# A pipeline of eleven bodies: the five in the middle written out instead of looped on the engines

## The chip, the cores and the metric

The kernel runs on one NeuronCore of a Trainium2 chip. The metric is the device time of one execution in microseconds (us), as the median of several runs. Each engine has its own stream of instructions: TensorE (PE: matmuls; PEld is its weight load, which the same sequencer issues), VectorE (DVE), ScalarE (ACT), GpSimd (POOL) and SyncE (SP, which issues DMAs). They meet only at semaphores.

## What is computed

The reference builds 82 tokens for each of 64 samples and runs one transformer layer on them:

```python
h = tokenizer(x)                                  # 4 patch tokens and 1 class token of 256
h = jnp.concatenate([h, txt], axis=1)             # + 77 text tokens: (64, 82, 256)
# attention, 16 heads of 16, on layernorm(h):
q, k = l2norm(q), l2norm(k)
g_dist = jnp.arccos(jnp.clip(einsum('bhsd,bhtd->bhst', q, k), -1 + EPS, 1 - EPS))
attn = (1.0 + g_dist) ** (-3.2)
k_tilde = attn / n_r[..., :, None] / n_c[..., None, :]   # sums over rows and columns
probs = k_tilde / sum(k_tilde, axis=-1)
h = h + (probs @ v) @ w_out.T + b_out
# feed-forward, hidden size 768, on layernorm(h):
h = h + (silu(x @ wg.T) * (x @ wu.T)) @ wd.T
```

## The kernel before

`tokenizer` makes the tokens (the first 166 us of the span) and is not touched. `transformer` works through `NG` = 8 groups of `G` = 8 samples, 656 rows of 256 each. It is a software pipeline written by hand: one call of a `body(it, before, now)` on an engine issues that engine's work for up to four groups at once. The set `now` holds the offsets that have work:

- offset 2: load of group it+2, layer norm, q and k (`moments1`, `normalise`, `turn`, `qk_proj`, `qk_unit`);
- offset 1: v and the scores of group it+1, and the arc cosine and the power of them (`values`, `scores`, `clip`, `logs`, `angle`, `power`);
- offset 0: weighting with v, output projection, residual, second layer norm, gate and up products of group it (`weighted`, `turn_back`, `project`, `residual`, `gate_up`, `sigmoid`, `mlp_unit`);
- offset -1: the down product of group it-1 and the store (`down`, `result`).

So it runs from -2 to 8: eleven bodies. The six at the ends have fewer offsets, or constants that differ, and are written out. The five in the middle (it = 1 to 5) have all four offsets and the same code; each engine runs them in a loop of its own. On an engine the text of a body is the order of its work: nothing is scheduled by a planner. Each body has a front half, a loop over eight steps s (one for each sample of the group), and a back half.

PE's part of the front half is, for each s: `weighted` (line 1358), `scores` (1266), `turn_back` (1368), `turn_o` (1375), `down` (1344) and `values` (1247). After step -1 stands the first `down`, so this is the first thing that PE does in a body. The back half begins with `project` (1386), then `turn` (1280), `qk_proj` (1295), and last the twelve `gate_up` units (1331). ScalarE's order around the front half is: `power` of the body before (992 and 995), then `logs` (945, 946), `out_turned` (1000), `weighted_out` (1007), and at s = 2 `rstd` (936, 938), which needs the moments that VectorE makes of the newly loaded group (`moments1`, 1062 and 1065, at the end of its step 1). VectorE begins a body with `result` of the first `down` (1139), then `weighted_out` (1161), `clip` (1114), `head_out` (1167 to 1173) and `key_mass` (1148, 1151); at s = 6 it runs `normalise` (1099) on the loaded group. GpSimd runs `difference` (889) once for each sample, after that sample's `logs`.

Every wait names a count, such as `pe.wait_ge(hid_ready, UNITS * (it - 1) + HK)`. Where `it` is a Python number this is a constant; where it is the loop's register the engine's sequencer works the count out first. Waits for PSUM banks go through `claim` (lines 797 to 812), which looks up the last reader of the bank in a list of jobs and waits for the same kind of count. The loop itself is line 824; its branch is reported under that line.

Of the kernel before, what the change touches and what calls it, by code (L numbers as in the profile page):

```python
# [40 lines left out]
NG = B // G  # L41
# [646 lines left out]
def transformer(nc, a, w, ps, h_all, out):  # L688
# [5 lines left out]
    with ExitStack() as stack:  # L694
# [122 lines left out]
        def iterate(eng, body):  # L817


            every = {-1, 0, 1, 2}  # L820
            body(-2, set(), {2})
            body(-1, {2}, {1, 2})
            body(0, {1, 2}, {0, 1, 2})
            with eng.Fori(1, NG - 2) as it:
                body(it, every, every)
            body(NG - 2, every, {-1, 0, 1})
            body(NG - 1, {-1, 0, 1}, {-1, 0})
            body(NG, {-1, 0}, {-1})

        def unit_place(u, q, k, e=0):  # L830

# [5 lines left out]
        def _(sync):  # L837
# [13 lines left out]
            def body(it, before, now):  # L851
# [13 lines left out]
                if 1 in now:  # L865
                    if 0 in now:
                        sync.wait_ge(h2_ready, (it + 1) * NR)
                    load(h_bias, it + 1, hr_loaded)

            iterate(sync, body)  # L870
            sync.wait_ge(stored, 32 * NG)

        @block.gpsimd
        def _(pool):
# [30 lines left out]
            def body(it, before, now):  # L905
# [12 lines left out]
                if 1 in now:  # L918
                    scale_values(it + 1, 0)

            iterate(pool, body)

        @block.scalar
        def _(act):
# [85 lines left out]
            def body(it, before, now):  # L1010
# [39 lines left out]
                if 1 in now:  # L1050
                    act.preload_act_table_set(LN_EXP)
                    for k, step in POWERS:
                        power(it + 1, k, step)

            iterate(act, body)

        @block.vector
# [427 lines left out]
```

## Time and profile before

| | us |
|---|---|
| median of 3 runs | 1051.07 |
| lowest, highest of them | 1046.12, 1053.03 |
| the profiled execution's own time | 1050.34 |
| its span, first to last instruction | 1048.5 |
| PE busy | 819.4 (78%) |
| ScalarE busy | 669.5 (64%) |
| VectorE busy | 654.4 (62%) |
| GpSimd busy | 351.0 (33%) |

All rows below are of one profiled execution. Times in them are us from the first instruction, unless they are marked ns. A share of busy time is an average over the tokenizer, the filling of the pipeline, its steady part and its emptying. The time of a change in the steady part is read between two neighbouring bodies. The granted clock of TensorE (PEclk) is 1.00 at 2.4 GHz and 0.50 at 1.2 GHz. In a row of a timeline, what stands in brackets is the idle time of that engine just before, and what ended it.

### The profile page before, as it was taken

The numbers are of one execution on the slowest core, as the hardware profiler recorded it, in microseconds if no ns is written. First come the engines' busy times: TensorE is split into PE (matmuls) and PEld (weight loads), VectorE is DVE, ScalarE is ACT, GpSimd is POOL, SyncE is SP. The second block draws the span as 40 slices with busy tenths as digits, with TensorE's granted clock in tenths as the row PEclk, the third lists the DMA queues.
The fourth block names the chain that finished last, engine by engine and source line by source line (L and its number), as shares of the span: only waits on it lengthen the run. The fifth ranks groups of instructions, "written<-read, shape, count | busy, mean of one in ns | idle before, by whom it ended". The sixth has DMA issues, their size and how long they took to land.

```text
span 1048.5 us, 18291 instructions
## 1 busy us (share of the span) xinstructions
PE 819.4 (78%) x6962; PEld 663.5 (63%) x6962; DVE 654.4 (62%) x1464; ACT 669.5 (64%) x753; POOL 351.0 (33%) x256
## 2 busy tenths in 40 slices
PE   5979535574488886988897889788978898697797
PEld 4844213363377775776776778676866786586596
DVE  0565653463766787668765777677677678665452
ACT  1212021699987894787778777796789689767120
POOL 3033240462382064205520642164126404600100
PEclk9989665676599998999998999899999999999889
DMA  9730002010001000100110011001100000100000
GB/s 307 257 104 1 0 11 80 13 31 1 1 2 60 1 27 6 56 3 21 37 31 3 27 31 31 3 28 31 32 2 27 31 1 1 56 2 1 27 1 26
DMA packets 23311, 36.93 MB, mean 35 GB/s; under 512 B 1424, under 2 KB 20496, under 8 KB 23104
## 3 DMA queue, kind: packets, MB, share of 16 engines
q1 hardware_dynamic: 21344, 29.40, 8.5%
q0 software_dynamic: 1888, 6.36, 1.9%
q8 instruction: 65, 1.06, 0.5%
q14 instruction: 14, 0.11, 0.0%
HBM read 30.05 MB, written 10.75 MB: 39 GB/s over the span
## 4 chain that ended last, share of the span: by engine, by line
PE 33%; ACT 24%; DVE 17%; issue 9%; DVEq 1%; DMA 0%; POOL 0%; ACTq 0%; SPq 0%
PE ps L1331 13%; PE ps L1344 5%; DVE key_mass L1148 5%; PE ps L1386 5%; ACT scores L946 4%; ACT scores L992 4%; ACT ln_one_plus_cos L945 4%; PE ps L1295 4%; ACT scores L995 3%; DVE scores L1114 2%; ACT scores L976 2%; DVE stats L1062 1%; ACT scores L979 1%; PE ps L1280 1%; DVE sigmoid L1130 1%
## 5 line engine op out<-in xcount | busy, mean ns | idle before, releaser
L889 POOL TENSOR_TENSOR scores<-ln_one_plus_cos,scores 82x1312 f32<-82x1312 f32 x64 | 191.5, 3003 | 67.0 <-ACT scores L946 66.7
L1344 PE MATMUL ps<-w_down,hidden 128*128 128x256 f32 x576 | 150.9, 417 | 15.7 <-issue 12.6
L882 POOL TENSOR_TENSOR v_weighted<-v_weighted 82x256 f32<-82x256 f32 x64 | 39.2, 613 | 344.5 <-DVE v_weighted L1151 344.5
L1344 PEld LDWEIGHTS ps<-w_down,hidden 128*128 128x128 f32 x576 | 117.1, 210 | 36.8 <-issue 14.1
L1114 DVE TENSOR_SCALAR scores<-ps 82x656 f32<-82x656 f32 x128 | 105.4, 828 | 27.0 <-PE ps L1266 27.0
L1148 DVE TENSOR_REDUCE key_mass<-scores 82x16 f32<-82x1312 f32 x64 | 95.2, 1487 | 11.3 <-ACT scores L995 11.0
L1368 PE MATMUL ps<-ident,outT 128*82 128x128 f32 x256 | 43.9, 298 | 72.4 <-ACT outT L1007 45.3
L1331 PE MATMUL ps<-x2T,w_gate_up 128*128 128x328 f32 x384 | 93.3, 324 | 7.1 <-DVE sigmoid L1130 3.6
L1331 PE MATMUL ps<-x2T_lo,w_gate_up 128*128 128x328 f32 x384 | 90.7, 318 | 6.0 <-DVE x2T_lo L1092 6.0
L945 ACT ACTIVATE ln_one_plus_cos<-scores 82x1312 f32<-82x1312 f32 x64 | 82.7, 1292 | 15.8 <-DVE scores L1114 14.0
L1331 PE MATMUL ps<-x2T,w_gate_up_lo 128*128 128x328 f32 x384 | 90.3, 316 | 0.0
L1130 DVE TENSOR_TENSOR sigmoid<-ps,sigmoid 128x328 f32<-128x328 f32 x96 | 47.2, 491 | 65.8 <-ACT sigmoid L986 65.8
L986 ACT ACTIVATE sigmoid<-ps 128x328 f32<-128x328 f32 x96 | 42.1, 439 | 72.2 <-PE ps L1331 72.0
L1368 PEld LDWEIGHTS ps<-ident,outT 128*82 128x82 f32 x256 | 26.0, 127 | 89.8 <-ACT outT L1007 32.5
L946 ACT ACTIVATE scores<-scores 82x1312 f32<-82x1312 f32 x64 | 82.4, 1288 | 0.0
L895 POOL TENSOR_TENSOR qT<-qT,head_row 128x328 f32<-128x328 f32 x64 | 44.6, 735 | 96.7 <-DVE qT L1123 96.7
L976 ACT ACTIVATE scores<-scores 82x2624 f32<-82x2624 f32 x32 | 76.3, 2390 | 0.2
L979 ACT ACTIVATE scores<-scores 82x2624 f32<-82x2624 f32 x32 | 76.1, 2385 | 0.0
L995 ACT ACTIVATE scores<-scores 82x2624 f32<-82x2624 f32 x32 | 75.5, 2384 | 0.3
L992 ACT ACTIVATE scores<-scores 82x2624 f32<-82x2624 f32 x32 | 75.5, 2382 | 0.1
L1331 PEld LDWEIGHTS ps<-x2T,w_gate_up 128*128 128x128 f32 x384 | 64.5, 191 | 16.0 <-DVE sigmoid L1130 7.6
L1331 PEld LDWEIGHTS ps<-x2T_lo,w_gate_up 128*128 128x128 f32 x384 | 65.4, 190 | 8.3 <-DVE x2T_lo L1092 8.3
(189 smaller groups left out, 1713.6 us busy)
## 6 DMA issues: line engine op xcount, KB each, us to landing
h_in<-tokens SPq DMA_DIRECT2D x8, 640.0 KB, 4.4
h_bias<-tokens SPq DMA_DIRECT2D x8, 640.0 KB, 4.4
out<-h SPq DMA_DIRECT2D x8, 640.0 KB, 3.4
tokens<-in_txt SPq DMA_DIRECT2D x1, 4928.0 KB, 37.2
patches<-in_patches SPq DMA_DIRECT2D x1, 2304.0 KB, 23.3
patches<-in_patches SPq DMA_DIRECT2D x1, 1536.0 KB, 16.9
h_in<-tokens SPq DMA_DIRECT2D x8, 128.0 KB, 4.3
h_bias<-tokens SPq DMA_DIRECT2D x8, 128.0 KB, 4.2
```

The source lines that it names most:

```text
L889: pool.tensor_tensor(sc[0:S, s, :], lnp[0:S, s % 2, :], sc[0:S, s, :], ALU.subtract).then_inc(x_ready, 1)
L945: act.activation(lnp[0:S, s % 2, :], sc[0:S, s, :], ACT.Ln, bias=1.0)
L946: act.activation(sc[0:S, s, :], sc[0:S, s, :], ACT.Ln, bias=1.0, scale=-1.0).then_inc(ln_ready, 1)
L976: act.activation(two(k), two(k), ACT.Tanh, scale=0.25).then_inc(tanh_ready, 1)
L979: act.activation(two(k), two(k), ACT.Arctan).then_inc(atan_ready, 1)
L992: act.activation(two(k), two(k), ACT.Ln, bias=1.0 + HALF_PI, scale=-2.0).then_inc(ln_g, 1)
L995: act.activation(two(k), two(k), ACT.Exp, scale=POWER).then_inc(a_ready, 1)
L1114: dve.tensor_scalar(sc[0:S, s, 4 * PAIR * q:4 * PAIR * (q + 1)].rearrange("p (b n) -> p b n", b=2), ps[0:S, 2 * q:2 * q + 2, 0:2 * PAIR], ...
L1148: dve.tensor_reduce(mass[0:S, k % 2, at], sc[0:S, 2 * k + i, :].rearrange("p (h q) -> p h q", q=S), AX.X, ALU.add).then_inc(mass_ready, 1)
L1331: last = pe.matmul(bank(b, HALF), w_[:, c, feats], x_[:, c, toks], start=(n == 0), stop=(n == len(terms) - 1))
L1344: last = pe.matmul(bank(b, C), hid[:, k, ROWS[t]:ROWS[t] + P], w.d[:, k, :], start=(k == 0), stop=(k == HK - 1))
L1368: last = pe.transpose(bank(b, P, S, n * P), outT[:, s % 2, n * S:(n + 1) * S], w.ident[:])
```

## The change

The helper that calls the bodies is rewritten. All eleven bodies are now issued one behind another in each engine's stream, with `it` a Python number in each, so the five middle ones stand in the stream five times instead of once.

```diff
         def iterate(eng, body):
-            every = {-1, 0, 1, 2}
-            body(-2, set(), {2})
-            body(-1, {2}, {1, 2})
-            body(0, {1, 2}, {0, 1, 2})
-            with eng.Fori(1, NG - 2) as it:
-                body(it, every, every)
-            body(NG - 2, every, {-1, 0, 1})
-            body(NG - 1, {-1, 0, 1}, {-1, 0})
-            body(NG, {-1, 0}, {-1})
+            before = set()
+            for it in range(-2, NG + 1):
+                now = {off for off in (-1, 0, 1, 2) if 0 <= it + off < NG}
+                body(it, before, now)
+                before = now
```

The sets `now` and `before` come out the same for every `it`, and so do the order of the work and the counts of the waits. Lines after the loop move up by 4 in the new file (1344 becomes 1340, and so on).

On PE, the end of the loop's body and what followed it, before:

```order
L1331 MATMUL ps<-x2T,w_gate_up 128x328
L1331 MATMUL ps<-x2T,w_gate_up_lo 128x328 x2
L1331 MATMUL ps<-x2T_lo,w_gate_up 128x328 x2
L824 REGISTER_ALU
L824 COMPARE_AND_BRANCH
L1344 MATMUL ps<-w_down,hidden 128x256 [waits hid_ready,gate_ready]
L1344 MATMUL ps<-w_down,hidden 128x256 x5
L1358 MATMUL ps<-scores,v_weighted 32x82 [waits vw_ready,hid_ready]
```

The branch goes back four times to the start of the loop's body, where on PE stood:

```order
L1340 REGISTER_ALU [waits gate_ready]
L1344 MATMUL ps<-w_down,hidden 128x256 [waits hid_ready]
L1344 MATMUL ps<-w_down,hidden 128x256 x5
L1355 ISA [waits hid_ready]
L1358 MATMUL ps<-scores,v_weighted 32x82 [waits vw_ready]
L1358 MATMUL ps<-scores,v_weighted 32x82 x15
```

On PE now, at the seam of bodies 1 and 2 (those of 2 to 5 read the same):

```order
L1327 MATMUL ps<-x2T,w_gate_up 128x328
L1327 MATMUL ps<-x2T,w_gate_up_lo 128x328 x2
L1327 MATMUL ps<-x2T_lo,w_gate_up 128x328 x2
L1340 MATMUL ps<-w_down,hidden 128x256 [waits hid_ready,gate_ready]
L1340 MATMUL ps<-w_down,hidden 128x256 x5
L1354 MATMUL ps<-scores,v_weighted 32x82 [waits vw_ready,hid_ready]
L1354 MATMUL ps<-scores,v_weighted 32x82 x15
```

The branch and the register instructions are gone, and the down product of the group before follows the last gate and up product directly. On VectorE, at s = 6 of the loop's body, before (REGISTER_ALU is register work ahead of a wait):

```order
L1113 REGISTER_ALU
L1114 TENSOR_SCALAR scores<-ps 82x656 [waits s_done]
L1105 REGISTER_ALU
L1107 TENSOR_TENSOR v_weighted<-ps,v_bias 82x16x16 [waits v_done]
L1107 TENSOR_TENSOR v_weighted<-ps,v_bias 82x16x16
L1099 TENSOR_SCALAR h_in<-h_in,mv,rstd 128x256 [waits rstd1_ready,mv1_ready]
L1099 TENSOR_SCALAR h_in<-h_in,mv,rstd 128x256 x5
```

and now, in body 2 (the last two lines are `normalise`):

```order
L1110 TENSOR_SCALAR scores<-ps 82x656 [waits s_done]
L1103 TENSOR_TENSOR v_weighted<-ps,v_bias 82x16x16 [waits v_done]
L1103 TENSOR_TENSOR v_weighted<-ps,v_bias 82x16x16
L1095 TENSOR_SCALAR h_in<-h_in,mv,rstd 128x256 [waits rstd1_ready,mv1_ready]
L1095 TENSOR_SCALAR h_in<-h_in,mv,rstd 128x256 x5
```

The tensor instructions keep their order and their waits; the register instructions between them are gone.

## Rows read from the trace of the kernel before

**Rows 1.** The page: its span, and the chain of waits by engine.

```profile
span 1048.5 us, 18291 instructions
...
PE 33%; ACT 24%; DVE 17%; issue 9%; DVEq 1%; DMA 0%; POOL 0%; ACTq 0%; SPq 0%
```

**Rows 2.** The waits of PE: us in total, times, longest us.

```profile
PE ps L1344 <- issue: 12.6, 4, 3.6
```

**Rows 3.** The loop's line: engine, operation, count, duration in ns (least, median, most).

```profile
L824 PEldq COMPARE_BRANCH  x5: 83/4600/5087, 455.2 to 856.2; - x5
...
L824 DVEq COMPARE_BRANCH  x5: 50/56/67, 458.1 to 859.3; - x5
...
L824 ACTq COMPARE_BRANCH  x5: 40/45/45, 468.2 to 869.4; - x5
```

**Rows 4.** Timeline of PE: the first down product of bodies 1 to 6.

```profile
353.41 2.85 PE L1344 MATMUL ps<-w_down,hidden 128*128 128x256 f32 x12
...
460.57 4.40 PE L1344 MATMUL ps<-w_down,hidden 128*128 128x256 f32 x12 [3.60 <-issue]
...
560.10 5.48 PE L1344 MATMUL ps<-w_down,hidden 128*128 128x256 f32 x12 [2.96 <-issue]
...
661.35 4.54 PE L1344 MATMUL ps<-w_down,hidden 128*128 128x256 f32 x12 [3.34 <-issue]
...
761.93 2.85 PE L1344 MATMUL ps<-w_down,hidden 128*128 128x256 f32 x12 [2.73 <-issue]
...
858.19 2.86 PE L1344 MATMUL ps<-w_down,hidden 128*128 128x256 f32 x12
```

**Rows 5.** Busy time by windows: us, PE, PEld, DVE, ACT, POOL; PEclk, DMA share, GB/s.

```profile
560.00:565.00 5.00, 4.90 (x12) 3.87 (x12) 0.00 (x0) 4.97 (x3) 0.00 (x0) 0.50 0.01 3
510.00:611.00 101.00, 86.61 (x827) 72.39 (x826) 70.96 (x164) 79.61 (x87) 37.91 (x26) 0.95 0.08 24
```

**Rows 6.** Timeline of ScalarE: its idle time in the first steps of bodies 1 to 5.

```profile
373.08 0.21 ACT L936 ACTIVATE rstd<-mv 128x6 f32<-128x6 f32 x1 [1.17 <-DVE mv L1065]
...
478.86 0.45 ACT L1007 ACTIVATE outT<-ps 128x328 f32<-128x328 f32 x1 [3.59 <-PE ps L1358]
481.55 0.21 ACT L936 ACTIVATE rstd<-mv 128x6 f32<-128x6 f32 x1 [2.25 <-DVE mv L1065]
...
578.05 0.45 ACT L1007 ACTIVATE outT<-ps 128x328 f32<-128x328 f32 x1 [2.61 <-PE ps L1358]
582.43 0.21 ACT L936 ACTIVATE rstd<-mv 128x6 f32<-128x6 f32 x1 [3.94 <-DVE mv L1065]
...
679.77 0.44 ACT L1007 ACTIVATE outT<-ps 128x328 f32<-128x328 f32 x1 [3.46 <-PE ps L1358]
682.47 0.21 ACT L936 ACTIVATE rstd<-mv 128x6 f32<-128x6 f32 x1 [2.25 <-DVE mv L1065]
...
781.36 0.21 ACT L936 ACTIVATE rstd<-mv 128x6 f32<-128x6 f32 x1 [3.54 <-DVE mv L1065]
```

**Rows 7.** The chain in order of time: the output projection of bodies 0, 1, 2, 5, 6.

```profile
306.98 5.43 PE ps L1386 x24
...
409.02 7.17 PE ps L1386 x24
...
510.88 5.45 PE ps L1386 x24
...
811.86 5.45 PE ps L1386 x24
...
907.65 5.43 PE ps L1386 x24
```

**Rows 8.** Timeline of VectorE and GpSimd at s = 6, bodies 1 and 5.

```profile
399.25 7.41 DVE L1099 TENSOR_SCALAR h_in<-h_in,mv,rstd 128x256 f32<-128x256 f32 x6
...
399.69 6.16 POOL L889 TENSOR_TENSOR scores<-ln_one_plus_cos,scores 82x1312 f32<-82x1312 f32 x2 [2.18 <-ACT scores L946]
...
807.21 2.02 DVE L1099 TENSOR_SCALAR h_in<-h_in,mv,rstd 128x256 f32<-128x256 f32 x6
...
808.97 6.07 POOL L889 TENSOR_TENSOR scores<-ln_one_plus_cos,scores 82x1312 f32<-82x1312 f32 x2 [2.17 <-ACT scores L946]
```

## The prediction, made before the changed kernel ran

> **What bounds the kernel now.** I read the page first. The span is 1048.5 us, and the chain that ended last divides between PE (33%), ScalarE (24%) and VectorE (17%), with 9% put down to "issue" [rows 1]. No engine is the bound throughout, so shares decide nothing here: what matters is which engine is waited for in the stretch that the change touches. Then I read the waits of PE. Most end on another engine. One group does not: the down product on line 1344 waited for nothing but "issue", exactly 4 times, 12.6 us in all [rows 2]. A loop of five rounds is repeated four times, so I asked for the loop's own line. On PE its branch took a median of 4600 ns and up to 5087; the least, 83 ns, is the last branch, which falls through. On VectorE the same branch took 50 to 67 ns and on ScalarE 40 to 45 [rows 3]. The loop's cost is one thing: PE's taken branch.
>
> The timeline of PE puts it in its place. At the four seams inside the loop PE stood idle for 3.60, 2.96, 3.34 and 2.73 us before the first down product. At the two seams in straight code (into body 1 and into body 6) there is no idle time [rows 4]. The idle time is shorter than the branch because the sequencer runs ahead: the branch begins while matmuls already issued are still running. There is a second cost. After three of the four stalls the twelve down matmuls took 4.40, 5.48 and 4.54 us, where they take 2.85 at the other seams [rows 4]. The clock explains it: from 560 to 565 us the granted clock was 0.50, which is 1.2 GHz, against a mean of 0.95 over a whole body [rows 5]. PE had just stood still before it fell.
>
> **What of it is on the path.** PE loses 12.63 us of idle time and 1.55 + 2.63 + 1.69 = 5.9 us of slow matmuls, 18.5 in all. Part could be hidden, because ScalarE is still busy with the powers of the body before when PE starts the new one. So I looked where ScalarE next runs dry. In body 1, which PE entered without a stall, it idled 1.17 us before `rstd`. In bodies 2 to 5 it idled 3.59 + 2.25 = 5.84, 2.61 + 3.94 = 6.55, 3.46 + 2.25 = 5.71 and 3.54 us [rows 6]. Both kinds of wait lead back to PE's late start: `weighted_out` waits for PE itself, `rstd` for VectorE's moments, and VectorE's queue begins with the result of the first down product, so everything behind it is late by the stall.
>
> **The change part by part.**
>
> The taken branch on PE goes four times. What it is worth on the path is ScalarE's idle time beyond that of body 1: 5.84 + 6.55 + 5.71 + 3.54 = 21.64, less 4 x 1.17 = 4.68, gives 16.96 us. What is late next is ScalarE itself: its own work then fills the front half, with that 1.17 us left. A second reckoning bounds this from above. From one output projection to the next the four loop-closing periods sum to 811.86 - 409.02 = 402.84 us; the period across the seam where the branch fell through is 907.65 - 811.86 = 95.79 [rows 7]. Four such periods would save 402.84 - 383.16 = 19.7 us. That is too much, because body 6 has no moments and no `normalise` of a new group. From below, if only the idle time after the powers were given back and the slow matmuls stayed, it would be 12.63 less the 1.17, four times, some 8 us. I take 17.0, which is read in the bodies concerned.
>
> The branches on VectorE and ScalarE go: 4 x 0.06 and 4 x 0.05 us [rows 3], issued while a tensor instruction is running, so nothing on the path. GpSimd's and SyncE's stand in the same case, since nobody waits for them at the seam.
>
> The register work ahead of the waits goes. Its cover is that the sequencer does it while the engine executes what was issued before. The test is the back half of a body, straight in body 0 and looped in body 5: from output projection to the next body's first down product it is 353.41 - 306.98 = 46.43 us in straight code and 858.19 - 811.86 = 46.33 in the loop [rows 4, 7]. The difference is 0.1 us a body, and in the loop's favour: I take nothing. If the cover were gone in the front half, with its short steps, some tenths of a us a body would come on top, in favour of the change.
>
> The five bodies stand in the code one after another, so PE takes in some 1650 matmul and weight-load instructions a body (827 + 826, [rows 5]) as straight code. The seams in straight code and the bodies 0 and 6 to 8 show PE doing this without a wait for issue on that scale: no second group like [rows 2] is in its list. Cost nothing; its upper bound is in the second rival.
>
> The Trainium skill (Runtime: NRT & Kernel Launch, Instruction fetch mechanics) says that instructions are prefetched in sequence only and that a taken branch to a place outside the pages held costs a fetch. By that rule, the trace agrees: 4.6 us on PE, whose body is long, and some 0.05 on engines with short bodies. The same section gives PE room for 2048 instructions, by which a body of some 1700 might have stayed inside and the branch been free; the measured 4600 ns decides, and by the page's count alone the change would have given nothing.
>
> **The sum.** 1050.34 - 17.0 = 1033.3 us for the profiled execution's own time (its span of 1048.5 with 1.8 around it). The median of the runs shown is 1051.07, 0.7 above it, so I forecast 1034.
>
> **The rivals.**
>
> *Fewer or more collisions of `normalise` with GpSimd.* In body 1 the six `normalise` instructions took 7.41 us, in body 5 2.02. In body 1 they began at 399.25 and GpSimd's `difference` at 399.69; in body 5 at 807.21 and 808.97 [rows 8]. So with a lead of 1.76 us they are through in time, and with one of 0.44 they are held until two instructions of GpSimd, 3.1 us each, are over. That costs 7.41 - 2.02 = 5.4 us, and the output projection after it ran slow as well, 7.17 against 5.45 [rows 7]: 7.1 us in all. What removes the lead is PE being late with the values at that step. Body 1 is the body that PE entered without a stall, so what happened there may be the rule for all. That is the rival on the other side: if the seams without a stall bring the step into the alignment of body 1 each time, bodies 2 to 5 each pay 7.1 us, and the time is 1050.3 - 17.0 + 28.4 = 1061.7. It decides in favour of no gain from the point at which more than two of the four collide (17.0 / 7.1 = 2.4). Against it: body 5 had the lead of 1.76 us with matmuls at full clock, and ScalarE's own work sets the times of both sides at that step, so a late PE is an accident of the clock there. I give one or two more collisions (1040 to 1048) 0.13, and three or four (1055 to 1062) 0.06. The collision in body 1 may also be missing: 1026, with 0.13.
>
> The Trainium skill (SBUF — State Buffer, Who interferes with whom) states that a VectorE instruction in a mode with two ports and a GpSimd instruction exclude each other for their whole length, and that the first to issue decides. Here the trace agrees: 6.16 us of GpSimd, and `normalise` longer by 5.4. By that rule a small change of timing can turn the order at this step.
>
> *The stall comes back elsewhere.* Had PE waited not for the branch but for its code in general, straight code would wait as well, at other places, and the time would stay at 1050. For it: every round of the loop was as long as new code. Against it: bodies 0 and 6 show no such wait. A variant is that the front half has another bound of its own just behind, and only the 8 us from below come back: 1042. Together 0.10.
>
> **How the numbers follow.** The forecast has 0.58: 1034, by itself 1030 to 1038. No collision at all 0.13 (1026), one or two more 0.13, stall elsewhere or half hidden 0.10, three or four more 0.06. The range that should hold 8 in 10 reaches from below the case without collision, 1024, to two more collisions, 1047. About 1% is what a measurement of this kernel tells from no change; that is 10.5 us, so faster means below 1040.6 and slower above 1061.6. Faster: 0.58 + 0.13 and half of the case with one or two more collisions, some 0.06, makes 0.77. Slower: nearly only the far end of the collisions, and what I have not thought of, 0.05. Within 1%: 0.18.
>
> **What would show it.** Right: no wait of PE's first down product for issue; these matmuls at 2.85 us at all six seams; ScalarE idle near 1.2 us before `rstd` in bodies 2 to 5; periods between output projections of 96 to 98 us; a back half still at 46.4. Wrong: a new group "issue" of several us in PE's waits; `normalise` at 5 us or more in several of bodies 1 to 5; or periods that stay near 101 us although PE's stall is gone, in which case ScalarE's idle time was not the stall's.

## The result and the profile after: slower by 1.2%

The changed kernel's median is 1056.41 us (13 runs, 1049.61 to 1066.49). The kernel before, on the same occasion, had 1045.99 (13 runs, 1035.83 to 1055.99). The ratio is 1.0124, with a 95% interval of 1.0089 to 1.0159. The forecast was 1034, with a range up to 1047.

One thing is needed to read the ratios here and below: they are taken over undisturbed runs, those within 1.5% of the fastest of the same kernel, and since the kernel before scatters by 3% (1024.67 to 1057.32 in its largest set, 35 runs), its slower runs drop out and a ratio is less favourable to the other kernel than the two medians, which are over all runs. Both are given.

The profiled execution of after took 1049.61 us, the fastest of its 13 runs. Its page, with the span, the busy time of the engines, the queue by which instructions are fetched (packets, GB/s, share) and the chain by engine; the lines that answer to [rows 1]:

```profile
span 1047.4 us, 17242 instructions
...
PE 811.6 (77%) x6962; PEld 660.1 (63%) x6962; DVE 665.7 (64%) x1464; ACT 669.6 (64%) x753; POOL 350.9 (34%) x256
...
q8 instruction: 55, 0.90, 0.4%
...
ACT 33%; PE 31%; DVE 15%; issue 4%; DVEq 1%; DMA 0%; POOL 0%; SPq 0%; ACTq 0%
```

"issue" has gone from 9% of the chain to 4%, and ScalarE has gone from 24% to 33%. The timeline of PE shows place by place that what the change was to remove is gone, for the first down product of bodies 1 to 6 (all line numbers of after are 4 lower than those of before):

```profile
353.20 2.86 PE L1340 MATMUL ps<-w_down,hidden 128*128 128x256 f32 x12
457.18 2.86 PE L1340 MATMUL ps<-w_down,hidden 128*128 128x256 f32 x12
554.68 2.86 PE L1340 MATMUL ps<-w_down,hidden 128*128 128x256 f32 x12
658.64 2.86 PE L1340 MATMUL ps<-w_down,hidden 128*128 128x256 f32 x12
764.31 2.86 PE L1340 MATMUL ps<-w_down,hidden 128*128 128x256 f32 x12
861.38 2.86 PE L1340 MATMUL ps<-w_down,hidden 128*128 128x256 f32 x12
```

Against [rows 4] there is no idle time ahead of any of them, and none ran at the lower clock. ScalarE's idle time before `rstd` is 1.18 us in all of bodies 1 to 5. Together with the wait ahead of `weighted_out`, [rows 6] had 3.5 to 6.6 us in bodies 2 to 5; now only bodies 2 and 4, each directly behind a body with a collision (below), have such a wait as well, of 1.79 us:

```profile
476.94 0.21 ACT L932 ACTIVATE rstd<-mv 128x6 f32<-128x6 f32 x1 [1.18 <-DVE mv L1061]
...
481.74 0.45 ACT L1003 ACTIVATE outT<-ps 128x328 f32<-128x328 f32 x1 [1.79 <-PE ps L1354]
...
678.40 0.21 ACT L932 ACTIVATE rstd<-mv 128x6 f32<-128x6 f32 x1 [1.18 <-DVE mv L1061]
```

And still the time did not fall. The chain in order of time gives the output projections of bodies 0 to 6:

```profile
306.84 5.43 PE ps L1382 x24
...
409.23 7.01 PE ps L1382 x24
...
508.33 5.43 PE ps L1382 x24
...
610.76 6.94 PE ps L1382 x24
...
716.29 7.08 PE ps L1382 x24
...
815.01 5.43 PE ps L1382 x24
...
910.85 5.43 PE ps L1382 x24
```

The periods are 102.4, 99.1, 102.4, 105.5, 98.7 and 95.8 us. The last is the 95.8 that the forecast took for its bound from above [rows 7]. Three projections, of bodies 1, 3 and 4, took 7 us instead of 5.43, as only body 1's did in [rows 7]. So I looked at the step ahead of them, s = 6, in a good body and in a bad one. The timeline of after, VectorE and GpSimd, first body 2, then body 3:

```profile
503.59 2.02 DVE L1095 TENSOR_SCALAR h_in<-h_in,mv,rstd 128x256 f32<-128x256 f32 x6
505.30 6.13 POOL L885 TENSOR_TENSOR scores<-ln_one_plus_cos,scores 82x1312 f32<-82x1312 f32 x2 [2.17 <-ACT scores L942]
...
600.90 7.40 DVE L1095 TENSOR_SCALAR h_in<-h_in,mv,rstd 128x256 f32<-128x256 f32 x6
601.11 6.08 POOL L885 TENSOR_TENSOR scores<-ln_one_plus_cos,scores 82x1312 f32<-82x1312 f32 x2 [2.19 <-ACT scores L942]
```

This is the collision of [rows 8]. In body 2 `normalise` has a lead of 505.30 - 503.59 = 1.71 us over GpSimd's `difference` and is through in 2.02; in body 3 the lead is 0.21 and it takes 7.40, which is 5.4 more. Why the lead is lost shows in PE's timeline of the same two steps, first body 2, then body 3:

```profile
500.70 0.61 PE L1364 MATMUL ps<-ident,outT 128*82 128x128 f32 x4 [1.58 <-ACT outT L1003]
...
501.41 0.28 PE L1243 MATMUL ps<-w_qkv_lo,x1T 128*82 128x256 f32 x1
...
596.52 0.84 PE L1364 MATMUL ps<-ident,outT 128*82 128x128 f32 x4 [1.57 <-ACT outT L1003]
...
597.64 0.41 PE L1243 MATMUL ps<-w_qkv_lo,x1T 128*82 128x256 f32 x1
```

and in the busy time by windows (us, PE, PEld, DVE, ACT, POOL, then the granted clock):

```profile
500.00:503.00 3.00, 2.30 (x30) 2.16 (x34) 1.61 (x6) 3.00 (x5) 2.88 (x1) 1.00 0.00 0
597.00:600.00 3.00, 3.00 (x16) 2.82 (x14) 1.59 (x4) 3.00 (x3) 1.92 (x1) 0.50 0.00 0
```

In the bad body PE's clock had fallen to half (0.50, 1.2 GHz) while it made the values. Each matmul took 0.41 us instead of 0.28, VectorE got the values late and had idled 1.18 us for them, and `normalise`, which stands behind the values in VectorE's queue, lost its lead:

```profile
600.23 0.75 DVE L1103 TENSOR_TENSOR v_weighted<-ps,v_bias 82x256 f32<-82x256 f32 x2 [1.18 <-PE ps L1243]
```

What PE did just ahead of the two steps gives no reason for the difference: in both it had idled the same, 1.58 and 1.57 us, for `outT`. PE's own list of waits names the consequence, the head that VectorE hands over too late while it is held:

```profile
PE ps L1371 <- DVE o L1169: 19.3, 4, 6.2
```

### The profile page after: what moved, and what is told of

It reads as the page before. It is cut to its first block, busy times and chain, and to the rows that moved or that the text cites. A ratio compares the mean times of both kernels' runs of the same rounds, so it can differ in the third digit from the quotient of the medians.

```text
span 1047.4 us, 17242 instructions
## 1 busy us (share of the span) xinstructions
PE 811.6 (77%) x6962; PEld 660.1 (63%) x6962; DVE 665.7 (64%) x1464; ACT 669.6 (64%) x753; POOL 350.9 (34%) x256
## 4 chain that ended last, share of the span: by engine, by line
ACT 33%; PE 31%; DVE 15%; issue 4%; DVEq 1%; DMA 0%; POOL 0%; SPq 0%; ACTq 0%
PE ps L1327 11%; ACT scores L988 7%; ACT scores L991 6%; PE ps L1382 5%; PE ps L1340 5%; PE ps L1291 4%; ACT scores L942 4%; ACT ln_one_plus_cos L941 4%; ACT scores L972 3%; DVE key_mass L1144 3%; DVE h_in L1095 3%; ACT scores L975 2%; ACT L1018 2%; ACT outT L1003 1%; PE ps L1313 1%
## 5 line engine op out<-in xcount | busy, mean ns | idle before, releaser
L1340 PE MATMUL ps<-w_down,hidden 128*128 128x256 f32 x576 | 144.0, 403 | 2.5 <-DVE h L1135 2.1
L1340 PEld LDWEIGHTS ps<-w_down,hidden 128*128 128x128 f32 x576 | 112.5, 202 | 21.3 <-DVE h L1135 4.0
L952 ACT ACTIVATE sq<-ps,q_bias 128x328 f32<-128x328 f32 x64 | 34.0, 531 | 61.0 <-PE ps L1291 56.1
```

The lines of the kernel that those rows point to most:

```text
L1340: last = pe.matmul(bank(b, C), hid[:, k, ROWS[t]:ROWS[t] + P], w.d[:, k, :], start=(k == 0), stop=(k == HK - 1))
```

## The experiments

The theory after the first look: the branch was worth what the forecast said, and more collisions ate it. The rivals: the collisions cost little and something else in straight code is slow; or it is the other engines' loops and register waits, not PE's. Each kernel was timed beside the kernel before on the same chip. A collision below is one body of 0 to 5 in which `normalise` was held (body -1 has a hold of some 1.8 to 2.5 us in every profile and is left out).

### The collision taken out, in straight code and in the loop

straight_wait is after with a wait in GpSimd's queue, and loop_wait is before with the same wait:

```
                     if 1 in now and s:
+                        if 2 in now and s == 6:
+                            pool.wait_ge(x1_ready, (it + 3) * NR)
                         difference(it + 1, s - 1)
```

> The changed kernel, and GpSimd's difference of sample 5 waits in addition until normalise of the loaded group is done, in every body that has both. Theory A (the gain of the missing branch is real, 17 us, and was spent on collisions of normalise with GpSimd, 7.1 us each, three of them in bodies 1 to 5 of the profile after): no normalise above 3 us in bodies 1 to 5, periods between output projections of 96 to 99 us, and a time near 1028 (1049.6 less 3 x 7.1), at least 10 us under the kernel before. Theory B (straight code costs in another way, by its fetch or by more stretches at the low clock whatever normalise does; the long normalise only takes time that would be waited anyway): the long normalise goes, but the time stays within 5 us of 1050 and periods stay at 101 to 105.

> The kernel before, with the same added wait of GpSimd. Theory A: only a collision in body 1 can go, and PE's four stalls of 3 us at the branch stay, so 1038 to 1046, 15 to 18 us slower than the straight code with this wait. Theory B: the loop is as fast as the straight code with this wait or faster.

straight_wait: 1029.71 us (1026.83 to 1033.13, 12 runs) beside 1044.93 for before; ratio 0.9959, 0.9918 to 1.0000. loop_wait: 1039.82 (1034.20 to 1045.75, 12 runs); ratio 1.0027, 0.9983 to 1.0072. In neither profile was `normalise` held in bodies 0 to 5. The straight code came out near its expected 1028. The loop is inside its range, but 10.1 us behind the straight code and not the 15 to 18 expected. How the wait works can be seen where the values were late, in body 4 of straight_wait (timeline, VectorE and GpSimd):

```profile
690.18 2.02 DVE L1097 TENSOR_SCALAR h_in<-h_in,mv,rstd 128x256 f32<-128x256 f32 x6
...
692.27 5.92 POOL L885 TENSOR_TENSOR scores<-ln_one_plus_cos,scores 82x1312 f32<-82x1312 f32 x2 [4.01 <-DVE h_in L1097]
```

GpSimd now waits 4.01 us instead of some 2.2, and nothing is held. The chain of straight_wait gives the output projections of bodies 0 to 5:

```profile
308.98 5.43 PE ps L1384 x24
...
406.04 5.43 PE ps L1384 x24
...
501.86 5.43 PE ps L1384 x24
...
597.68 5.43 PE ps L1384 x24
...
694.66 5.43 PE ps L1384 x24
...
791.70 5.43 PE ps L1384 x24
```

The periods are 97.1, 95.8, 95.8, 97.0 and 97.0 us: undisturbed, straight code is as quick as the second reckoning of the forecast allowed. In bodies 0 and 4 the clock fell here too, without a collision; the fall in body 4 cost 96.97 + 97.04 - 2 x 95.82 = 2.4 us over two periods. loop_wait's profiled execution took 1045.26 us and had four stalls on PE:

```profile
PE ps L1346 <- issue: 12.9, 4, 3.5
```

With the collision out of both, the profiled executions are 1045.26 - 1027.74 = 17.5 us apart. The forecast's term for the four branches was 17.0. But the medians are only 1039.82 - 1029.71 = 10.1 apart, so the typical execution of the loop seems to lose less on the branch than the one profiled.

straight_norm3 and loop_norm3 take the collision out in another way: `normalise` stands at step 3 instead of 6, in after and in before.

```
+                    if proj and s == 3:
+                        normalise(x1, h_in, mv1, rstd1, mv1_ready, rstd1_ready, it + 2, x1_ready)
                     if out_ and s in MASS_AT:
...
-                    if proj and s == 6:
-                        normalise(x1, h_in, mv1, rstd1, mv1_ready, rstd1_ready, it + 2, x1_ready)
```

> The changed kernel with normalise of the loaded group moved on VectorE from step 6 to step 3, ahead of key_mass, for which GpSimd's next instructions wait; so the two cannot meet in bodies 1 to 5. No wait is added. Theory A: normalise takes 2.0 us in bodies 1 to 5, time near 1028, like the version with the wait or some us less, since GpSimd is not held up before the last logs. Theory B: no gain, within 5 us of 1050.

> The kernel before with normalise moved to step 3 in the same way. Theory A: 1038 to 1046, 15 to 18 us slower than the straight code with normalise at step 3. In the loop VectorE is late by PE's stall at this point, so part of the gain may be lost again. Theory B: no slower than the straight code with normalise at step 3.

straight_norm3: 1036.24 (1034.08 to 1038.14, 12 runs), ratio 0.9983, 0.9951 to 1.0015, periods of 96.4 and 98.1 by turns. loop_norm3: 1041.70 (1038.23 to 1047.67, 12 runs), ratio 1.0053, 1.0017 to 1.0089. Nothing was held in either. The early place costs 1036.24 - 1029.71 = 6.5 us against the wait in straight code, where 1028 or less was expected, so it is the worse mend. But it shows the same thing: without the collision straight code leads. The gain of straight code is 5.5 us here, where 15 to 18 were expected, and the loop's line on PE in loop_norm3's profile fits a small gain:

```profile
L824 PEldq COMPARE_BRANCH  x5: 76/236/4516, 447.4 to 844.1; - x5
```

The median is 236 ns where [rows 3] had 4600. The four taken branches lasted 4452, 4516, 236 and 222 ns: two long and two short, in a loop like that of before.

### Which engine's loop it is

pe_straight is before with PE's stream alone written out, pe_loop the opposite: every other engine written out and PE looped. Both edit `iterate`:

```
+            if eng is nc.tensor:
+                before = set()
+                for it in range(-2, NG + 1):
...
+                return
             every = {-1, 0, 1, 2}
```

(for pe_loop the first line has `is not`). straight_again is after, unchanged, on the same chip.

> The changed kernel once more, unchanged, for a second profile and a median on the same chip as the others. Theory A (time = that of the straight code with GpSimd's wait, 1029.7, plus 7.1 for each collision of normalise): a median near 1056 means 3 to 4 collisions in bodies 1 to 5 of a typical execution; the profile shows n of them at a time near 1028.5 + 7.1 n. Theory B (the added wait helped in another way): time and count do not go together.

> TensorE's stream written out as in the changed kernel, the four other engines' streams looped as before. Theory A (only PE's taken branch matters; register waits and the other branches cost nothing): like the changed kernel, 1050 to 1060, with 3 to 4 collisions and no stall at PE's seams. Theory B (the straight streams of VectorE, ScalarE and GpSimd bring the collisions, by issuing a little earlier or later): 1030 to 1040, few collisions.

> TensorE's stream looped as before, the four others written out. Theory A: like the kernel before, median 1040 to 1047, stalls of about 3 us at PE's seams in most rounds, at most one or two collisions. Theory B: stalls and collisions both, 1060 or more.

Beside 1041.04 for before: straight_again 1051.46 (1046.18 to 1057.36, 4 runs; 1.0124, 1.0040 to 1.0208), with collisions in bodies 1, 2 and 4; pe_straight 1050.54 (1041.09 to 1057.43, 4 runs; 1.0035, 0.9948 to 1.0122), with collisions in bodies 0 and 4; pe_loop 1033.40 (1032.22 to 1055.74, 4 runs; 0.9945, 0.9882 to 1.0007), with one, in body 0. This points to PE's stream: written out alone it gives a median within a microsecond of after's, and the loops and register waits of the other engines are worth nothing that shows. It is no proof, since each median is of four runs that lie 11 to 24 us apart, and the intervals of pe_straight and pe_loop include no difference from before. straight_again missed its expectation: three collisions were to give 1028.5 + 3 x 7.1 = 1049.8, and its profiled execution took 1057.36. The periods say where the rest is. From the output projection of body 0 to that of body 6 it took 604.5 us, against 604.0 in the profile of after, also with three collisions; it began them 3.4 us later and took 4.1 us more behind them. So two executions with three collisions each differ by 7.75 us, nearly all of it in the filling and the emptying of the pipeline.

The surprise is pe_loop, below its expected 1040 to 1047. Its page and loop line read

```profile
q8 instruction: 29, 0.48, 0.2%
...
L831 PEldq COMPARE_BRANCH  x5: 76/208/239, 457.3 to 839.6; - x5
```

All four taken branches were short, from 208 to 239 ns, PE had no stall, and the periods behind body 1 were 95.6 us. The instruction queue fetched 29 packets, where executions with two long branches fetched 47 and those with four 65: nine for each long branch. In pe_loop's trace no packet of that queue begins between 438.5 and 841.4 us, while in the profiles with long branches two begin within 1.3 us of the start of each. A long branch is thus one that fetches PE's code anew, and a short one finds it there.

### The stall put back into straight code

straight_stall is after with a wait for an instruction of GpSimd that comes late in the seam, ahead of the first down product of bodies 2 to 5:

```
                 b = claim(pe, it, before, now, "down", t)
+                if t == 0 and 2 <= it <= 5:
+                    pe.wait_ge(ln_g, it * HV + 2)
```

> The changed kernel, and PE's first down product of bodies 2 to 5 waits in addition for the first ln of the powers, which ends some 4.2 us after the last gate and up product: a stall like that of the branch, without a branch. Theory A (the stall itself shifts the later steps so that the collisions are avoided): few collisions, some 17 us more than the straight code with GpSimd's wait, so 1043 to 1050, and under the changed kernel's 1056. Theory C (the collisions come by chance of the clock and the stall does not prevent them): 3 or more collisions, 1065 or more.

Measured 1058.75 (1058.05 to 1063.20, 4 runs); ratio 1.0202, 1.0144 to 1.0260. Body 2's first down product in the timeline of PE:

```profile
465.49 4.51 PE L1342 MATMUL ps<-w_down,hidden 128*128 128x256 f32 x12 [4.28 <-issue]
```

All four stalls were 4.28 us, the matmuls behind them ran at the lower clock, and the periods of bodies 1 to 5 were 102.4 us, without one collision there (only body 0 had one). So such a stall of 4.28 us costs 102.4 - 95.8 = 6.6 us. The expectation was half right: the collisions did go where the stall was, but the price of the stall was put too low, and the time came out 9 us above the range expected for it, and above the 1051.46 of straight_again, where less was expected. The rival, three or more collisions in spite of the stall, fell.

### The lead changed on purpose

straight_fill is after with PE making the values ahead of `turn_back` in steps 4 to 7; it was meant to give VectorE the values earlier and `normalise` a longer lead, without a wait. straight_fill_wait is the same with GpSimd's wait. In both, the list of jobs behind `claim` is put in the same order; that part of the edit is left out here. loop_again is before, unchanged.

```
                     if s >= 0 and 1 in now:
                         scores(it, s, before)
+                    if s in V_AT and 1 in now:
+                        values(it, V_AT[s], before, now)
                     if s >= 0 and 0 in now:
                         turn_back(it, s, before, now)
...
-                    if s in V_AT and 1 in now:
-                        values(it, V_AT[s], before, now)
```

> The changed kernel, and in steps 4 to 7 PE computes v of the next group before it waits for ScalarE's outT, not after (with the banks handed out in that order). No wait is added. Theory D (the collision comes when the clock falls in PE's idle time before the values, which makes v late and takes normalise's lead of 1.7 us over GpSimd down to 0.2 to 0.4): v is done some 1.4 us earlier whether the clock falls or not, the lead is near 3 us, no normalise is held up, and the time is 1025 to 1032. Theory C (the alignment of VectorE and GpSimd decides without the clock and without the values): collisions go on in two to four bodies, 1045 or more.

> The same with GpSimd's wait for normalise added. Theory D: the wait finds normalise done and changes nothing, so within 3 us of the version without it. Theory C: 10 us or more faster than it.

> The kernel before once more, unchanged, for a second profile. Theory E (PE's taken branch costs 4.4 to 5.1 us only in those rounds in which the body's code has to be fetched again, and 0.2 us in the others, which differs from one execution to the next): time = 1028 + 4.3 for each branch of over 4 us + 7.1 for each collision, within 5 us; and fewer instruction blocks on queue 8 than 65 where branches are short. Theory F (the branch always costs the same in this kernel): four long branches again.

straight_fill missed its expectation in lead and time: 1060.07 (1057.32 to 1062.90, 6 runs; ratio 1.0174, 1.0120 to 1.0228). The lead had shrunk to between 1.46 and 1.49 us in bodies 1 to 5, with no fall of the clock ahead of them; why it shrank was not looked into. In body 0 it was 0.65, at full clock, and `normalise` was held the whole 5.4 us: what decides is the lead, and the fall of the clock is one way to lose it. Bodies 1 to 5 gave a dose between the two cases. Body 2, VectorE and GpSimd:

```profile
508.40 4.67 DVE L1096 TENSOR_SCALAR h_in<-h_in,mv,rstd 128x256 f32<-128x256 f32 x6
...
509.88 6.01 POOL L886 TENSOR_TENSOR scores<-ln_one_plus_cos,scores 82x1312 f32<-82x1312 f32 x2 [2.18 <-ACT scores L943]
```

With 1.48 us five of the six `normalise` instructions get through and the last is held for one instruction of GpSimd: 4.67 - 2.02 = 2.65 us. The scale is then complete. Unheld, the six starts spread over 1.61 us (the 2.02 less the last one's own 0.4); with a lead of 1.70 or more nothing is held, with 1.46 to 1.49 the last is (2.6 to 2.7 us), and with 0.21 to 0.65 they lose 5.4 us. The slack of the good bodies was 1.71 - 1.61 = 0.1 us. straight_fill_wait, with the same order on PE, took 1029.95 (1027.16 to 1031.76, 6 runs; 0.9892, 0.9841 to 0.9943), so the wait alone took away 30.1 us on one chip.

loop_again: 1043.89 (1033.71 to 1056.98, 12 runs; 0.9989, 0.9945 to 1.0033). Its profiled execution had two long branches and collisions in bodies 0 and 5:

```profile
L824 PEldq COMPARE_BRANCH  x5: 76/243/5182, 459.3 to 861.1; - x5
```

From 1028 for straight_wait, 8.6 for the two branches and 14.2 for the collisions, the sum for it is 1051; the execution took 1056.98, 6 more, outside the 5 that I had allowed. The 7.1 us for a collision were too few: the two periods around body 5, between the output projections at 711.57 and 914.36 us, sum to 202.8, 11.2 above two undisturbed ones of 95.8. Another 2.4 us came behind body 6, where the last period was 77.6 against 75.2 in straight_wait. The clock was also low for longer (its mean was 0.886, against 0.904 in straight_wait).

### A version without an added wait

straight_first is after with VectorE's queue in another order at step 6: `normalise` ahead of the values, so that the part that must not meet GpSimd no longer stands behind the part that can be late.

```
+                    if proj and s == 6:
+                        normalise(x1, h_in, mv1, rstd1, mv1_ready, rstd1_ready, it + 2, x1_ready)
                     if score and s in V_AT:
                         values(it + 1, V_AT[s])
                     if proj and out_ and s == 1:
                         moments1(it + 2)
-                    if proj and s == 6:
-                        normalise(x1, h_in, mv1, rstd1, mv1_ready, rstd1_ready, it + 2, x1_ready)
```

> The changed kernel with normalise of the loaded group and the values of step 6 changed round on VectorE: normalise first. No wait is added, PE's order is that of the changed kernel. Theory D (a fall of the clock makes v late, and normalise stands behind v): normalise no longer stands behind v, so its lead over GpSimd is 2.1 to 2.4 us whether the clock falls or not, more than the 1.61 us that its first five starts need; none is held in bodies 0 to 5, and the time is 1027 to 1035. Theory C (something else holds normalise in bodies with a fallen clock, or the added wait helped otherwise): held normalise in two to four bodies, 1045 or more.

Measured 1024.43 (1021.90 to 1026.49, 6 runs), beside 1046.09 for before (1030.05 to 1054.54, 11 runs); ratio 0.9867, 0.9815 to 0.9919. Its slowest run is faster than the fastest of before on that chip. In body 1 the clock fell at that step again (windows, columns as above):

```profile
396.00:399.00 3.00, 2.35 (x12) 2.33 (x13) 1.22 (x4) 3.00 (x4) 2.94 (x1) 0.62 0.02 5
```

and it made no difference (timeline, VectorE and GpSimd):

```profile
399.29 2.01 DVE L1095 TENSOR_SCALAR h_in<-h_in,mv,rstd 128x256 f32<-128x256 f32 x6
401.22 0.74 DVE L1103 TENSOR_TENSOR v_weighted<-ps,v_bias 82x256 f32<-82x256 f32 x2
401.23 5.96 POOL L885 TENSOR_TENSOR scores<-ln_one_plus_cos,scores 82x1312 f32<-82x1312 f32 x2 [2.19 <-ACT scores L942]
```

The lead was 1.94 us, and 2.26 to 2.37 in the other bodies. Nothing was held in bodies 0 to 5, as expected, and the time is 2.6 us below the range expected. The loop with this order was not run.

## Why the prediction was wrong

**The step that failed: the count of collisions.** The prediction carried the one collision of before over, held that "a late PE is an accident of the clock there", and gave three or four more a chance of 0.06. Its own ground was that the lead had been 1.76 us where the clock was full. An accident of the clock it was, but not a rare one. The sentence also hid how small the margin was: of the 1.76 us, 1.61 are used up by `normalise` itself, and a fall of the clock takes 1.3 to 1.5 us of the lead, so in this order every fall at this step is a collision. I compared the lead with the other case's 0.44 and not with what it has to cover, and I took the one fall in one execution for their rate. In the profiles of before, after, straight_again, pe_straight, pe_loop, straight_stall and loop_again the six instructions were held exactly in the bodies in which the clock fell in the few microseconds ahead, and in no other: 13 of 42 bodies. Where PE's stream was straight and had no stall it was 8 of 18 (3, 3 and 2 in the profiles), in the others 5 of 24.

The rival had named the condition: body 1 is the one that PE enters without a stall. With straight_wait and loop_wait, which have the same order on PE and VectorE, bodies 1 to 5 of nine profiles can be sorted by it. Of the 14 that PE entered after a stall (a long branch, or the wait of straight_stall) the clock fell at step 6 in none. Of the 31 that it entered without one it fell in 11: 8 of 21 in straight streams, and 3 of 10 in looped ones, where the branch into the body was short or there was none. So the bodies behind a stall were free of the fall, and the change, which removes the stalls, leaves bodies 2 to 5 as open to it as body 1 was. The counts are small, and how a stall would keep the fall away is not shown.

What the collisions are worth shows in the medians: 1056.41 - 1029.71 = 26.7 us between after and straight_wait (two chips, on which before had 1045.99 and 1044.93), but only 1044.93 - 1039.82 = 5.1 between before and loop_wait (one chip).

**The price of a collision was right for the hold and too low for the whole.** 7.1 us was forecast: 5.4 for the hold and 1.7 for the slow projection. The periods show the whole. Around body 1 of after the two sum to 102.39 + 99.10 = 201.49 us, 9.8 above two undisturbed ones of 95.82; around body 4 of pe_straight, between the output projections at 604.46 and 805.32 us, it is 9.2. Left out were the values that come late (1.18 us of idle time on VectorE) and the next body, whose front half is 1.2 to 1.7 us longer. A fall of the clock without the hold costs 2.4 (body 4 of straight_wait), which leaves 6.8 to 7.4 for the hold and the slow projection. The 1049.61 - 1027.74 = 21.9 us between the profiled executions of after and straight_wait, 7.3 for each of the three, is net of the two falls in straight_wait and of what lies outside bodies 0 to 6. The rival on the other side was described as it happened in mechanism and place; the chance given to it was wrong. The median of after, 1056.41, is 6.8 above the profiled 1049.61. That needs no fourth collision, since straight_again took 1057.36 with three; what the median executions had was not profiled.

**The branch was right in kind, and its size was read from one execution.** No wait for issue at the seams, 2.86 us for each first down product, 1.18 us of idle time on ScalarE: as forecast. The term of 17.0 measured 17.5 where all four branches are long, as in the profile that was read, though between two single executions that differ in their clock falls too. It is 10.1 between the medians; profiled executions of the same loop with two short branches (loop_norm3, loop_again) and of pe_loop with four fit that, though what the median executions had was not seen. The median of 4600 ns in [rows 3] was taken for a property of the code, and it is one of that execution.

**The balance of the medians.** The branch gives 10.1, the collisions cost 26.7 - 5.1 = 21.6 more than before: together +11.5, against 1056.41 - 1045.99 = +10.4 measured. This splits the difference and is no second measurement of it: the four medians must add up, but for the 1.1 us between the two chips' medians of before. By straight_again's 1051.46, on a third chip, the collisions come out 5.0 lower.

**The terms put at nothing were right.** The register waits and the branches of the other engines cost nothing that shows (pe_straight's median stands with after's, on four runs each). The back half in straight code is still 554.68 - 508.33 = 46.35 us. Straight code gave no wait for issue at any seam, and its undisturbed period is 95.8. So "the stall comes back elsewhere" fell.

**The two rules.** For the exclusive port the runs are the better witness now: the holds come in whole instructions of GpSimd's 3.0 us, none, one or two, as the lead is cut. By the Trainium skill (SBUF — State Buffer, Who interferes with whom), a two-port VectorE instruction and a GpSimd instruction exclude each other for their length; the trace agrees, with 2.65 and 5.4 us. On the branch the prediction set PE's room for 2048 instructions (the Trainium skill, Runtime: NRT & Kernel Launch, Instruction fetch mechanics) aside, since the measured 4600 ns decided. The short branches, 208 to 239 ns with nothing fetched, are what that rule allows for a body of some 1650. The long ones, in the same code, go against it, and there the measured 4.4 to 5.2 us decide.

**What stays open.** Why the clock falls at step 6 in some bodies and not in others, after idle times of 1.57 and 1.58 us, and what a stall at the seam has to do with it. A missing stall is not enough of a reason: straight_fill had none and no fall in bodies 1 to 5, and pe_loop had none and its one fall in body 0. And what makes PE's branch long or short from one round to the next.

## What to carry to other kernels

A stall that is removed moves everything behind it, so for each pair of instructions that must not meet (here a two-port VectorE group and GpSimd) compare the lead with the length of what it must cover, not with zero: here 0.1 us of slack stood against falls of the clock that take 1.3 to 1.5. Put the group that must not meet the other engine ahead of the one that may come late in its queue, or let the other engine wait, and only then judge a change such as this; written out, with that order, the kernel took 1024.43 us, where written out alone it took 1056.41 (before had 1046.09 and 1045.99 beside them). And read a loop's branch from several executions before a sum is built on it.

## What the runs showed of the hardware

- PE's taken branch over a body of some 1650 instructions took either 208 to 243 ns or 4.4 to 5.2 us, both in one execution of one kernel. The instruction queue carried 29, 47 and 65 packets for none, two and four long ones.
- A stall of 4.28 us on PE cost 6.6 us of the period, with the clock low behind it (twelve matmuls in 4.51 us instead of 2.86).
- The same idle time of 1.57 to 1.58 us on PE was followed by a granted clock of 0.50 in one body and of 1.00 in another.
